# Attention stage of a decoder layer: scores from 32-row strips, a mix computed already turned with column-strip weights, and a seven-stage order over batches

**Trace summary.** One profiled execution on the slowest core, in us unless ns is written; L12 is line 12 of the kernel. 1 busy time (PEld: TensorE's weight loads), 2 busy tenths in 40 slices (PEclk: granted clock), 3 DMA queues, 4 the chain that ended last, 5 costly groups with the idle time before them and its releaser, 6 DMA issues. The chain is left out here.

```text
span 1587.3 us, 23084 instructions
## 1 busy us (share of the span) xinstructions
PE 1243.0 (78%) x7183; PEld 878.4 (55%) x7183; DVE 1067.6 (67%) x2113; ACT 739.4 (47%) x1585; POOL 696.1 (44%) x533
## 2 busy tenths in 40 slices
PE   6777777777777749999999999931299999999950
PEld 2222322322223227777787777721289898999950
DVE  4898998989999955555565555568545555555523
ACT  4555454654546425555545555420045455555424
POOL 2465565756657553333233332222524445554430
PEclk8898998989999879999989999855699999999985
DMA  3000000000000012222222222210214434443225
GB/s 95 13 14 1 14 0 13 14 0 13 0 1 0 1 29 58 70 66 57 70 63 70 67 56 70 64 66 0 83 61 88 81 98 108 83 100 71 38 27 211
DMA packets 60731, 80.64 MB, mean 51 GB/s; under 512 B 10208, under 2 KB 52896, under 8 KB 57504
## 3 DMA queue, kind: packets, MB, share of 16 engines
q1 hardware_dynamic: 47808, 58.70, 12.8%
q0 software_dynamic: 12288, 17.05, 6.5%
q10 hardware_dynamic: 576, 4.19, 0.6%
HBM read 42.00 MB, written 21.14 MB: 40 GB/s over the span
## 5 line engine op out<-in xcount | busy, mean ns | idle before, releaser
L489 POOL TENSOR_TENSOR scan_hc<-scan_state,scan_c_sb 128x1024 f32<-128x1024 f32 x128 | 309.0, 2416 | 213.1 <-DVE scan_state L423 202.4
L423 DVE TENSOR_TENSOR_SCAN scan_state<-scan_decay,scan_drive_ps 128x512 f32<-128x512 f32 x256 | 297.3, 1203 | 0.2
L217 PE MATMUL scan_y_ps<-scan_hc,all_ident 128*128 128x512 f32 x520 | 276.4, 658 | 3.1 <-POOL scan_hc L489 3.1
L1603 DVE TENSOR_TENSOR expert_hid_lo<-expert_hid,expert_hid_hi 128x512 fp32r<-128x512 f32 x128 | 88.5, 691 | 175.5 <-ACT expert_hid_hi L1587 166.2
L1500 POOL DMA_INDIRECT acc<-expert_rows,expert_lst x64 | 111.9, 1749 | 177.2 <-DVE expert_rows L1629 162.6
L1582 ACT ACTIVATE expert_hid<-expert_h_ps,expert_b 128x512 f32<-128x512 f32 x128 | 88.2, 689 | 198.9 <-PE expert_h_ps L523 171.7
L320 ACT ACTIVATE scan_decay<-scan_delta,scan_a_neg 128x508 f32<-128x508 f32 x256 | 169.4, 716 | 7.2 <-POOL scan_delta L483 7.2
L348 ACT ACTIVATE scan_c_sb<-scan_c_ps 128x512 f32<-128x512 f32 x128 | 76.6, 598 | 200.5 <-PE scan_c_ps L210 200.5
L416 DVE TENSOR_TENSOR scan_drive_ps<-scan_dx,scan_b_ps 128x512 f32<-128x512 f32 x256 | 162.8, 681 | 7.0 <-DVEq L400 2.5
L205 PE MATMUL scan_b_ps<-scan_bcs,scan_sel 96*128 96x512 bf16 x128 | 52.9, 413 | 138.8 <-DVE scan_drive_ps L416 138.7
L217 PEld LDWEIGHTS scan_y_ps<-scan_hc,all_ident 128*128 128x128 f32 x520 | 105.8, 207 | 87.5 <-issue 78.8
(11 more groups left out here) (228 smaller groups left out, 2708.7 us busy)
## 6 DMA issues: line engine op xcount, KB each, us to landing
attn_qz<-attn_q_parts SPq DMA_DIRECT2D x128, 128.0 KB, 2.6
weights_w<-w SPq DMA_DIRECT2D x16, 1024.0 KB
table<-all_row SPq DMA_DIRECT2D x32, 132.0 KB, 1.8
scan_xT<-xT SPq DMA_DIRECT2D x8, 512.0 KB, 4.0
attn_ctxT<-ctxT SPq DMA_DIRECT2D x32, 128.0 KB, 2.5
acc<-all_row SPq DMA_DIRECT2D x32, 128.0 KB, 1.7
final_a<-acc SPq DMA_DIRECT2D x4, 1024.0 KB, 7.1
out<-final_o ACTq DMA_DIRECT2D x4, 1024.0 KB, 5.7
```

What stands on the lines that cost most here:

```text
L217: last = pe.matmul(y_ps[k][:], ident[0][:], hc[:, n % RING, k, :], start=False, stop=(n == NS - 1))
L423: dve.tensor_tensor_scan(state[:, n % RING, k, :], decay[:, n % RING, k, :, :].rearrange("p b t -> p (b t)"), drive_ps[k][:], 0.0, ALU.mul ...
L489: pool.tensor_tensor(hc[:, n % RING, :, :], state[:, n % RING, :, :], c_sb[:, n % RING, :].unsqueeze(1).broadcast_to([P, KH, GT]), ALU.mul ...
L1603: dve.tensor_tensor(hid_lo[:, f % RING_H, :], hid[:, f % 2, :], hid_hi[:, f % RING_H, :].bitcast(F32), ALU.subtract).then_inc(hid_ready, 1)
```

**Old kernel.**

| what | value |
|---|---|
| median of the runs | 1593.45 us |
| profiled execution: its own time, its span | 1589.16 us, 1587.3 us |
| PE (TensorE matmul) busy | 1243.0 us (78%) |
| DVE (VectorE) busy | 1067.6 us (67%) |
| ACT (ScalarE) busy | 739.4 us (47%) |
| POOL (GpSimd) busy | 696.1 us (44%) |
| granted clock, mean of the run | 0.897 |

**Task.**

```python
def _L0_xattn_ref(query, key, value, Wq, Wk, Wv, Wo, ln_gamma, ln_beta):
    Q = query @ Wq.T
    K = key @ Wk.T
    V = value @ Wv.T
    Q = _layernorm(Q, ln_gamma, ln_beta)
    K = _layernorm(K, ln_gamma, ln_beta)
    Q = Q.reshape(B, S, NUM_HEADS, D_K).transpose(0, 2, 1, 3)
    ...
    scores = jnp.einsum('bhqd,bhkd->bhqk', Q, K) / np.sqrt(D_K).astype(np.float32)
    attn = jax.nn.softmax(scores, axis=-1)
    context = jnp.einsum('bhqk,bhkd->bhqd', attn, V)
    context = context.transpose(0, 2, 1, 3).reshape(B, S, D_MODEL)
    return context @ Wo.T
```

**Patch.** The queries are no longer spread by DMA. `shifted_scores` takes 32 rows of keys and queries at a time (two heads, 256 columns), as four matmuls on four row strips of the array. `mix_values` has the values as the stationary operand (32 columns, with zeros for the other head of a pair) and the probabilities as the moving one; the four strips of output columns hold different heads, and a second set of matmuls with ones gives the sums, spread over the same layout. The mix so comes out turned, `turn_mix` goes away, and the reciprocal is taken of 256 sums per partition, not of 16. The sign of the maximum moves into the constant `pick`. Rounding the queries and keys, splitting the mix and the last normalisation move to GpSimd, copying the values and one addition to ScalarE. All orders are rewritten, with up to seven batches in work.

```diff
-        qz = [s.sb(f"qz{i}", [P, 2, KH, HEADS // KH, P], F32R) for i in range(2)]
-        v1 = [s.sb(f"v1{i}", [P, HEADS, DK + 1]) for i in range(2)]
+        vz = [s.sb(f"vz{i}", [P, HEADS // 2, 4, DK]) for i in range(2)]
+        one_z = s.sb("one_z", [P, 4, DK])
...
+            for i in range(-AHEAD, FIRST):
+                step(Seq(0, i), live(i))
             with eng.Fori(0, LOOPED) as i:
-                step(Seq(i, 2), "XABCD")
-                step(Seq(i, 3), "XABCD")
+                step(Seq(i, FIRST), live(FIRST))
+                step(Seq(i, FIRST + 1), live(FIRST))
...
-    products(pe, s_ps[i][:], [(k_hi[q.parity][:, k, :], k_lo[q.parity][:, k, :], hi, lo)], True, True)
+    for n, (kx, qx) in enumerate(((k_hi, q_hi), (k_hi, q_lo), (k_lo, q_hi))):
+        for j in range(4):
+            rows = slice(32 * j, 32 * j + 32)
+            pe.matmul(s_ps[j][:, 2 * k * P:2 * (k + 1) * P], kx[q.parity][rows, k, :],
+                      qx[q.parity][rows, k, :, :].rearrange("p e t -> p (e t)"),
+                      start=(k == 0 and n == 0), stop=False, skip_group_check=True)
...
-    for h in (2 * pair, 2 * pair + 1):
-        last = pe.matmul(o_ps[:, h * (DK + 1):(h + 1) * (DK + 1)], prob[q.parity][:, h, :],
-                         v1[q.parity][:, h, :], start=True, stop=True)
+    for e in range(2):
+        for n in range(2):
+            c = (KH * n + k) * P
+            for j in range(4):
+                value = vz[q.parity][:, 4 * k + j, 2 * e:2 * e + 2, :] if n == 0 else one_z[:, 2 * e:2 * e + 2, :]
+                last = pe.matmul(o_ps[32 * j:32 * j + 32, c:c + P], value.rearrange("p s d -> p (s d)"),
+                                 prob[q.parity][:, 4 * j + 2 * k + e, :], start=(k == 0 and e == 0 and n == 0),
+                                 stop=(e == 1), skip_group_check=True)
```

More of the change, by code:

```diff
@@ L58, in __init__ @@
         self.nc, self.ctx, self.tag = nc, ctx, tag
+        self.sems = []
     def sb(self, name, shape, dt=F32):
@@ L543, in since, with attention_phase @@
         eng.wait_ge(sem, count)
-def attention_phase(nc, x1, ident, gate_all, const, ctxT_dram, table_dram, acc_dram, choice, row, row_stored):
+def attention_phase(nc, x1, ident, gate_all, const, ctxT_dram, table_dram, acc_dram, choice, row, row_stored, finished):
     with ExitStack() as ctx:
@@ L574, in attention_phase @@
         kT = [s.sb(f"kT{i}", [P, KH, P]) for i in range(2)]
-        q_parts = [s.sb(f"q_parts{i}", [P, 2, KH, 2, P], F32R) for i in range(2)]
+        q_hi = [s.sb(f"q_hi{i}", [P, KH, 2, P], F32R) for i in range(2)]
+        q_lo = [s.sb(f"q_lo{i}", [P, KH, 2, P], F32R) for i in range(2)]
         k_hi = [s.sb(f"k_hi{i}", [P, KH, P], F32R) for i in range(2)]
         k_lo = [s.sb(f"k_lo{i}", [P, KH, P], F32R) for i in range(2)]
-        qz = [s.sb(f"qz{i}", [P, 2, KH, HEADS // KH, P], F32R) for i in range(2)]
         qb = s.sb("qb", [P, KH, 2, P], BF16)
         kb = s.sb("kb", [P, KH, P], BF16)
-        v1 = [s.sb(f"v1{i}", [P, HEADS, DK + 1]) for i in range(2)]
-        top = s.sb("top", [P, HEADS])
-        neg_top = s.sb("neg_top", [P, 4, 32], BF16)
-        ntT = s.sb("ntT", [P, P], BF16)
+        vz = [s.sb(f"vz{i}", [P, HEADS // 2, 4, DK]) for i in range(2)]
+        one_z = s.sb("one_z", [P, 4, DK])
+        top = s.sb("top", [P, 4, 32], BF16)
+        topT = s.sb("topT", [P, P], BF16)
         prob = [s.sb(f"prob{i}", [P, HEADS, P]) for i in range(2)]
[L587 to L590, removed]
+        inv_sum = s.sb("inv_sum", [P, KH * P])
+        mixT = s.sb("mixT", [P, KH * P])
+        mixT_hi = s.sb("mixT_hi", [P, KH * P], F32R)
+        mixT_lo = s.sb("mixT_lo", [P, KH * P], F32R)
         res = s.sb("res", [P, D])
-        o_stats = s.sb("o_stats", [P, 1, 6])
-        o_mv = s.sb("o_mv", [P, 1, 2])
+        o_stats = s.sb("o_stats", [P, 6])
+        o_mv = s.sb("o_mv", [P, 2])
         o_lnv = s.sb("o_lnv", [P, 1])
         o_rstd = s.sb("o_rstd", [P, 1])
-        x2T = s.sb("x2T", [P, KH, P])
+        x2T = s.sb("x2T", [P, KH * P])
         g_exp = s.sb("g_exp", [P, EXPERTS])
@@ L610, in attention_phase, with live @@
         m = {n: s.sem(n) for n in names}
         ctx_loaded = [s.sem(f"ctx_loaded{i}") for i in range(2)]
-        qz_moved = [s.sem(f"qz_moved{i}") for i in range(2)]
-        LOOPED = (NT - 4) // 2
-        BLANKS = 5
+        AHEAD = 6
+        FIRST = 2
+        LOOPED = (NT - AHEAD - FIRST) // 2
         def passes(eng, step):
-            step(Seq(0, -1), "XA")
-            step(Seq(0, 0), "XAB")
-            step(Seq(0, 1), "XABC")
+            def live(i):
+                return [n for n in range(AHEAD + 1) if 0 <= i + n < NT]
+            for i in range(-AHEAD, FIRST):
+                step(Seq(0, i), live(i))
@@ L621, in passes, with capped @@
             with eng.Fori(0, LOOPED) as i:
-                step(Seq(i, 2), "XABCD")
-                step(Seq(i, 3), "XABCD")
[L624 to L627, removed]
+                step(Seq(i, FIRST), live(FIRST))
+                step(Seq(i, FIRST + 1), live(FIRST))
+            for i in range(FIRST + 2 * LOOPED, NT):
+                step(Seq(0, i), live(i))
+        def capped(count):
+            return min(count, NT) if isinstance(count, int) else count
@@ L648, in store, with step @@
                     sp.dma_start(acc_dram[ds(q.b * SEQ, SEQ), :], row[q.parity][:, 0:D]).then_inc(row_stored[q.parity], 16)
[L650 to L660, removed]
+                def step(q, live):
+                    if 6 in live:
+                        load_ctx(q.plus(6))
+                    if live == [5, 6]:
+                        choice.load(sp)
+                    if 0 in live:
+                        store(q)
                 passes(sp, step)
@@ L697, in _, with halve_k @@
-                copy_x1(Seq(0, 0))
-                for i in range(2):
[L699 to L703, removed]
+                def halve_k(q):
+                    pool.tensor_copy(kb[:], kT[q.parity][:]).then_inc(m["qkb_ready"], 1)
@@ new lines, in rest_of_k, with normalise @@
+                def rest_of_k(q):
+                    pool.wait_ge(m["k_high"], q.b + 1)
+                    pool.tensor_tensor(k_lo[q.parity][:], kT[q.parity][:], k_hi[q.parity][:].bitcast(F32), ALU.subtract).then_inc(m["qk_low"], 1)
+                def normalise(q):
+                    pool.wait_ge(m["o_rstd_ready"], q.b + 1)
+                    since(pool, row_stored[q.parity], 32 * q.half)
+                    pool.sem_inc(m["o_rstd_seen"], 1)
+                    pool.tensor_scalar(row[q.parity][:, 0:D], res[:], o_mv[:, 0:1], o_rstd[:, 0:1], ALU.subtract,
+                                       ALU.mult).then_inc(m["x2_ready"], 1)
@@ new lines, in round_mix, with rest_of_mix @@
+                def round_mix(q):
+                    pool.wait_ge(m["mix_ready"], q.b + 1)
+                    since(pool, m["o_ready"], q.b)
+                    pool.sem_inc(m["mix_seen"], 1)
+                    pool.tensor_copy(mixT_hi[:], mixT[:]).then_inc(m["mixT_high"], 1)
+                def rest_of_mix(q):
+                    pool.wait_ge(m["mixT_high"], q.b + 1)
+                    pool.tensor_tensor(mixT_lo[:], mixT[:], mixT_hi[:].bitcast(F32), ALU.subtract).then_inc(m["mixT_ready"], 1)
@@ new lines, in step @@
+                def step(q, live):
+                    if 2 in live:
+                        halve_k(q.plus(2))
+                    if 0 in live:
+                        normalise(q)
+                    if 2 in live:
+                        round_q(q.plus(2))
+                    if 4 in live:
+                        copy_x1(q.plus(4))
+                    if 2 in live:
+                        rest_of_q(q.plus(2))
+                        rest_of_k(q.plus(2))
+                    if 5 in live:
+                        split_ctx(q.plus(5))
+                    if 1 in live:
+                        round_mix(q.plus(1))
+                        rest_of_mix(q.plus(1))
+                    if 3 in live:
+                        halve_q(q.plus(3))
+                        round_k(q.plus(3))
@@ L704, in _ @@
+                for i in range(2):
+                    pool.memset(vz[i][:], 0.0)
+                pool.memset(one_z[:, 1:3, :], 0.0)
+                pool.memset(one_z[:, 0::3, :], 1.0)
+                pool.memset(top[:], 0.0)
+                for sem in finished:
+                    pool.sem_clear(sem)
                 passes(pool, step)
@@ L716, in project_q @@
                     pe.wait_ge(m["x1T_ready"], q.b + 1)
-                    since(pe, m["qkn_ready"], q.b)
-                    products(pe, q_ps[:], [(x1T_hi[:, k, :], x1T_lo[:, k, :], q_w_hi[:, k, :], q_w_lo[:, k, :]) for k in range(KH)],
+                    since(pe, m["qk_ready"], q.b)
+                    products(pe, q_ps[:, 0:D], [(x1T_hi[:, k, :], x1T_lo[:, k, :], q_w_hi[:, k, :], q_w_lo[:, k, :]) for k in range(KH)],
                              True, True).then_inc(m["q_ready"], 1)
```

(146 more changed lines are left out.)

240 lines of the change are left out of this document (84 added, 156 removed).

**After the run.** New time over old: 0.9422, so faster.

The changed kernel takes 1502.26 us (median; 1497.78 to 1502.74) against 1596.14 us of the kernel before in the same comparison: a ratio of 0.9422 with a 95% interval of 0.9393 to 0.945, about 94 us less. The profiled executions have spans of 1587.3 and 1496.0 us, so 91.3 us of it are in the traces.

What follows compares the result with a forecast made beforehand. TensorE was taken to bound the attention at 14.64 us per batch; with TensorE at 10.3, a ring of 11.7 us would take over, saving 2.9 us x 32 = 94 us, less about 10 for fill: 1509 us, range 1465 to 1565.

Steps and rivals of the forecast that it cites:

- The direction: Whole kernel: faster, with chance 0.88; within half a per cent 0.06, slower 0.06.
- the bound: Attention: TensorE bounds it, its order of work repeating every 14.64 us, about 468 us for 32 batches.
- the ring: Attention after the change: scores, four maxima, copied maximum, scalings, exponentials make a new period of 11.7 us, above TensorE's 10.3.
- the fill: Pipeline of the attention: a longer fill gives back about 10 us of the 94 us saved.
- two terms: TensorE per batch: exact scores from 3.8 to 1.0 us, 2.8 less; mix from 3.7 to 2.4 us, 1.3 less.
- GpSimd's new work: Attention: GpSimd takes on work, but stays below the forecast period of 11.7 us.
- The rival: Mix on TensorE: column strips do not overlap, mix costs 7 us or more, kernel 1610 us; slower had chance 0.06.

**Why the prediction was right, and where a step missed.**

The main cause: TensorE set the pace of the attention, and strips of the array that work side by side took about 3.6 us of work per batch off it, while the rewritten orders kept the other engines' waits from taking most of that back. At the full level of the clock the exact scores fell from 2.7 to 1.2 us per batch and the mix from 3.7 to 1.8, and 0.2 of turning the mix went; of this 2.76 us came out of the mean period (13.86 to 11.10 us). It needs both, strips and orders. The old operations in the old orders took about 1592 us. The new operations in the old orders took 1681.7 us, with TensorE waiting 3.40 us per batch for the rounded mix. The new orders with the mix's strips issued in turn and all exact scores on one strip took 1622.6 us. Both together take 1502.3 us.

The prediction gave 1509 us, within 1465 to 1565; the measured time is 1502.3. The direction and the bound were right; that the figures lie so near is in part luck, as the ring, the fill and the sizes of two terms missed.

- It said that TensorE bounds the attention, 14.64 us per batch, 468 us in 32. The bound was right, the size too high: the granted clock of that one batch was 0.88, that of the stage 0.96, and the mean period was 13.86 us.
- It said that the exact scores fall from 3.8 to 1.0 us per batch, and the mix from 3.7 to 2.4 us if column strips overlap as row strips do. Measured 1.2 and 1.8 us after. The 3.8 was partly at the lower level of the clock; at the full level it was about 2.7 (four times 0.68 us, as at 807.86 to 808.54 us). So the scores gave 1.5 us and not 2.8, and the mix 1.9 and not 1.3. With all exact scores on one strip a call of twelve matmuls took 1.63 us, not 0.61. For four row strips of 512 columns the Trainium skill (TensorE: Matmul & The Clock Gate, Measured speedup vs the span model) gives 3.07 times; this case, with 256 columns, shows 1.63 / 0.61 = 2.7 times.
- It said that a ring through scores, maxima, copied maximum, scalings and exponentials would then set a period of 11.7 us. This step failed. The mean period is 11.10 us, and the maxima were done at 813.06 us while TensorE came to turn them at 814.40, so 1.3 us of that ring were slack. The ring on which TensorE waited, 44.0 us in 31 batches, passes through the output projection, the residual, the moments and the last normalisation, which the change had moved to GpSimd, where it takes 1222 ns and not 414. With that normalisation alone back on VectorE the kernel took 1486.9 us. In a batch of each at the full level of the clock the path from the residual to TensorE's restart was 0.43 us shorter and the period 0.12, as other waits then took its place; by my estimate most of the 15 us goes with less time at the lower level (granted clock from the first to the last normalised row 0.98, not 0.95). The prediction had named GpSimd's new work as harmless because its sum stays below the period. The sum was not the question; its place in a ring was.
- It said that the longer fill gives back about 10 us. It gave nothing back: from the scan's last matmuls to the first normalised row it took 48.8 us before and 43.8 after.
- The errors cancelled in part. The period fell by 2.76 us and not 2.94, which is 6 us less over 32 batches, and the fill was 15 us better than forecast.
- The rival, column strips that do not overlap, did not come about. Issuing the mix so that neighbours share a strip cost 38 us, and even then two strips ran at a time.

What stays open: why the granted clock fell to 0.81 with the scores on one strip and 0.80 with the new operations in the old orders, but was 0.96 after the change (each from 650 to 950 us); the runs show the levels, not the cause. How much of the 90 us that the new operations cost in the old orders goes with that clock was not separated. What the new orders would bring to operations exactly as heavy as before was not run; the run with the mix's strips in turn and the scores on one strip, at 1622.6 us, less 1.3 us per batch by which its mix and scores are heavier than before, gives some 12 us as an estimate. These orders include the moves of work to GpSimd and ScalarE, of which only the last normalisation was tried alone. Why four row strips started together when issued one after the other, and column strips only two at a time, is not shown either.

**What to carry to other kernels.**

When work is taken off the engine that bounds a stage, look for every ring of waits that was hidden below its period, and sum each with the instruction's time on the engine to which it moves. Expect the next ring close behind: here 0.43 us off the one that bound gave 0.12 us. A cheaper operation in an old order can be slower than the costly one, if it needs all of its input where the old one took it in parts: plan operation and order together. An engine with time to spare is a good place only for work through which no ring passes that binds, or soon will.

**What the runs showed of the hardware that was not expected.**

- Row strips did not wait for each other's place in the program. Twelve matmuls of the exact scores, issued as three of strip 0, three of strip 1 and so on, started as three groups of four of a kind in all 64 calls of the run, and took the same 0.61 us as when issued round the strips. The Trainium skill (TensorE: Matmul & The Clock Gate, The mechanism) says that matmuls start strictly in program order; here the order of issue and the records differ, and the measurement decides.
- Column strips issued strip after strip overlapped two at a time: sixteen matmuls in about 2.3 us, against 0.9 us when issued round the four strips.
- The same normalisation took 414 ns on VectorE before, 1222 ns on GpSimd, and a median of 702 ns (402 to 950) on VectorE in the new orders, where GpSimd was at work beside it. Those of 0.90 us and more contain a whole subtraction of 0.72 us on GpSimd, and the two with GpSimd idle took 411 ns; no run took GpSimd's work away.
- A reciprocal of 256 elements per partition took 1.75 us on VectorE, four times the 0.42 us of the multiplication behind it.
